# A folded cross-attention and mixture-of-experts kernel: gate columns inside the values, tables beside attention steps, and the routed row list by 0/1 products

## Chip, core and metric

The kernel runs on one core of a Trainium2 chip, in one launch. The metric is device time in microseconds. The engines are named PE (matrix products), ACT, DVE, POOL and SP; SP, ACT and POOL also issue DMAs, and PEld is PE's loading of the stationary operand.

## What is computed

Four batches of 1024 tokens of 256 features attend to 154 context rows each (one head, layer norm ahead of it, residual after it). Then comes a layer norm, a shared feed-forward block (256 to 1024 to 256, silu) and eight experts of the same shape, of which each token takes its two best by a linear gate, with softmax weights over the two.

```python
scores = einsum('bqd,bkd->bqk', qp, kp) * scale
ctx = einsum('bqk,bkd->bqd', softmax(scores), vp)
x = x + einsum('bqd,ed->bqe', ctx, Wo) + bo
...
shared = silu(x_flat @ shared_w1.T) @ shared_w2.T
top_k_gates, top_k_idx = top_k(x_flat @ gate_w.T, 2)
gates = zeros((T, 8)).at[arange(T)[:, None], top_k_idx].set(softmax(top_k_gates))
selected = einsum('ted,te->td', expert_out, gates)   # expert_out: each expert's silu MLP
x = x + shared + selected                            # x_flat is the layer norm of x
```

## The kernel before

Every engine has its own program and waits on semaphores; the order of the work is written out by hand. The program has four stages.

**Set-up.** SP issues the loads: context, four attention weights, six small vectors, four pieces of x (one per batch), then the first three raw halves of feed-forward weights. PE folds the attention weights into two matrices, `fa` (for the scores) and `fc` (for the values), and makes tables for each of the four batches: scores (L641), bias (L647) and values (L653). The gate logits ride along in attention as nine more columns (eight experts and a mean). Their part of the values is made apart: L663 to L676 fold the gate into `fcg`, and 32 matrix products of nine columns (L684) make the columns of all batches. ACT moves tables to SBUF, DVE moves the values (L1102) and those columns (L1115). DVE also takes the moments of all 32 tiles of 128 tokens (L1140) and turns them into reciprocal deviations in a chain of 15 operations over all tiles (`first_norm`).

**Attention**, steps i = 0 to 32. Step i transposes x of tile i (L700), makes scores of tile i-1 (L710), transposes the probabilities of i-2 (L719) and multiplies the values for i-3 (L728). DVE adds the bias and finds the minimum, and adds the result to x four steps later. PE's scores of tile i wait until DVE has copied the gate columns of tile i-1 out of PSUM (`sg_done`). POOL makes the rows of the second norm (`second_norm`, L508 to L515), SP stores them to DRAM (`store_rows`, L391) as f16 pairs of high and low part. From step 2 on, PE also transposes raw weights ("banks" of 512 columns, L746; 72 in all, 8 per matrix pair, 4 per half), and ACT (`weight_high`, L998) and DVE (`weight_low`, L1192) write them as scaled f16 pairs. The scale of a half is a power of two from the sum of squares of that half: ACT squares and adds in two pieces (L911) at banks 1 and 2 of the half before, DVE adds the two (`norm`, L1160), PE sums over partitions with a matrix of ones right behind bank 3 (`sum_squares`, L756), DVE takes the exponent (`scale`).

**Shared beats.** Feed-forward tiles of 256 tokens; a tile is four beats of 12 up (L796) and 12 down (L812) products. ACT and DVE work on the hidden values between them (L1057, L1062, L1503). Twelve shared tiles, beats 0 to 47, run while the last 64 banks are made and DVE routes the tokens: `choose` in beats 2 to 5, `count` on PE in beat 8, `places` in 9 to 11, `split_places` in 12 and 13, `tile_weights` in 15 to 18, the exponential of the gates on ACT in beat 9 (with two table loads). A token's two choices each get a slot in a list ordered by expert. POOL then scatters 64 times 128 pairs (row number, gate) to that slot in DRAM (L524), SP reads the list back (L442), PE turns it (L848), and DVE writes `tok` and `yrow`, the row numbers to gather and to add to (`slot_tokens`). The junk rows of unused slots come from a list filled before.

SP's program has one queue. In each beat it stores two rows of the second norm, and at the first beat of a tile it issues the transposed loads of the next tile (`rows_in_order`, L404), in that order of the program; the last eight rows need DVE's last Newton steps, three in each of beats 4 to 7.

**Routed tiles.** 36 tiles of gathered tokens (71 halves of 128): POOL gathers rows (L552), SP transposes them (L412), PE multiplies with the expert's weights, DVE scales by the gate (L1487), POOL adds the result to a DRAM buffer (L563). The program order on POOL is gather of tile j+2, then adding of tile j. The last four shared tiles follow, while sums are read back and added.

## Time and profile before

| | us |
|---|---|
| median of 3 runs | 741.11 (740.35 to 743.62) |
| the profiled execution, own time | 742.14 |
| its span, first to last instruction | 740.4 |
| busy PE, PEld, DVE, ACT, POOL | 693.7, 608.4, 363.5, 435.7, 316.5 |

The profiled execution's time is its span and 1.7 us around it, and lies 1.0 us above the median. Busy time is the time with at least one instruction at work on the engine; the rest of the span is idle. Windows are stretches from the span's start. The clock is the granted clock of PE as a share of 2.4 GHz: 0.50 is 1.2 GHz.

### The profile page before, as it was taken

Reading aid. Unit: us, or ns where it says so; the run is one execution under the profiler, and the core shown is the slowest. Engines: PE = TensorE matmul, PEld = TensorE weight load, DVE = VectorE, ACT = ScalarE, POOL = GpSimd, SP = SyncE. Lnnn points to the kernel's source line nnn. Section 1 sums busy time; section 2 is a strip of 40 time slices with the busy share of each in tenths; the row PEclk is TensorE's granted clock in tenths of the full one; section 3 lists DMA queues with packets and bytes.
Section 4 is the critical chain, followed back from the end, with each engine's and each line's share of the span. In section 5 each row is a group of like instructions: output and inputs, shape, how many; then the busy total and the mean of one; then the engine's idle time right before and its main releaser. Section 6 shows DMA issues by size and latency. Waiting matters only on the chain.

```text
span 740.4 us, 17298 instructions
## 1 busy us (share of the span) xinstructions
PE 693.7 (94%) x5994; PEld 608.4 (82%) x5994; DVE 363.5 (49%) x852; ACT 435.7 (59%) x774; POOL 316.5 (43%) x320
## 2 busy tenths in 40 slices
PE   5989998887898989799999999999999999999988
PEld 5868887766797978588888888888888888877877
DVE  4447787887765655343333333333333333333374
ACT  2148788785798967355555555555555555555543
POOL 2000478170774752325544554455445544533200
PEclk9799999999999999899999999999999999999999
DMA  8920242443599750224444444444444444453395
GB/s 273 372 75 1 86 115 94 150 136 121 81 151 118 133 77 9 72 46 77 74 79 76 83 70 76 80 80 72 77 75 79 76 76 79 73 63 45 50 294 187
DMA packets 107312, 74.99 MB, mean 101 GB/s; under 512 B 62466, under 2 KB 102273, under 8 KB 107233
## 3 DMA queue, kind: packets, MB, share of 16 engines
q1 hardware_dynamic: 82096, 39.47, 22.5%
q0 software_dynamic: 15680, 18.69, 16.4%
q10 hardware_dynamic: 9456, 15.73, 8.6%
q8 instruction: 55, 0.90, 0.5%
q14 instruction: 25, 0.20, 0.1%
HBM read 38.33 MB, written 22.03 MB: 82 GB/s over the span
## 4 chain that ended last, share of the span: by engine, by line
PE 76%; issue 8%; POOL 5%; DMA 4%; DVE 3%; ACT 3%; SPq 1%; ACTq 0%; POOLq 0%; DVEq 0%
PE bank L796 33%; PE bank L812 33%; POOL wts L508 2%; PE bank L746 2%; POOL wts L513 2%; ACT wts L911 1%; PE bank L653 1%; PE bank L710 1%; DMA ln_rows<-wts 1%; POOL wts L515 1%; PE bank L728 1%; DMA wts<-in_L_xattn_Wo_dram 1%; PE bank L641 1%; DMA stage<-expert_sums 1%; ACT wts L998 1%
## 5 line engine op out<-in xcount | busy, mean ns | idle before, releaser
L796 PE MATMUL bank<-work,wts 128*128 128x256 f16 (+1 forms) x2640 | 314.0, 268 | 12.1 <-DMA work<-stage 4.9
L812 PE MATMUL bank<-wts,work 128*128 (+1 forms) x2472 | 306.6, 274 | 4.9 <-DVE xres L1477 2.7
L796 PEld LDWEIGHTS bank<-work,wts 128*128 (+1 forms) x2640 | 249.0, 98 | 44.5 <-issue 8.5
L1057 ACT ACTIVATE work<-bank,tab 128x512 f32<-128x512 f32 (+1 forms) x220 | 143.7, 659 | 226.4 <-PE bank L796 220.5
L812 PEld LDWEIGHTS bank<-wts,work 128*128 128x128 f16 x2472 | 239.2, 98 | 39.3 <-issue 3.8
L1503 DVE SCALAR_TENSOR_TENSOR work<-work,tab 128x512 f16<-128x512 f32 x192 | 144.4, 752 | 199.5 <-ACT work L1062 199.3
L563 POOL DMA_INDIRECT expert_sums<-stage,yrow x71 | 123.5, 1739 | 185.3 <-DVE stage L1487 164.4
L1062 ACT ACTIVATE work<-work,tab 128x512 f16<-128x512 f32 (+1 forms) x220 | 151.6, 694 | 6.8
L552 POOL DMA_INDIRECT stage<-ln_rows,tok x71 | 70.5, 993 | 37.4 <-issue 21.0
L524 POOL DMA_INDIRECT slot_rows<-tokf,slot_u x64 | 63.5, 992 | 51.3 <-issue 33.9
L508 POOL TENSOR_SCALAR wts<-xres,lgm,rstd 128x256 f32<-128x256 f32 x32 | 19.5, 608 | 103.0 <-DVE rstd L1239 103.0
L1487 DVE TENSOR_SCALAR stage<-bank,tab 128x256 f32<-128x256 f32 x71 | 31.1, 479 | 60.4 <-PE bank L812 60.4
L1192 DVE SCALAR_TENSOR_TENSOR wts<-bank,wscale,wts 128x512 f16<-128x512 f32 x72 | 52.0, 745 | 12.3 <-ACT wts L998 12.3
L998 ACT ACTIVATE wts<-bank,wscale 128x512 f16<-128x512 f32 x72 | 47.1, 681 | 13.0 <-PE bank L746 8.5
L728 PE MATMUL bank<-wts,work 77*128 77x266 f32 x128 | 34.2, 388 | 0.0
L710 PE MATMUL bank<-wts 128*128 128x163 f32 x128 | 24.0, 309 | 1.9 <-ACT wts L969 1.1
L710 PEld LDWEIGHTS bank<-wts 128*128 128x128 f32 x128 | 20.1, 189 | 6.9 <-ACT wts L969 3.1
L728 PEld LDWEIGHTS bank<-wts,work 77*128 77x128 f32 x128 | 21.8, 190 | 2.3
L515 POOL TENSOR_TENSOR wts<-wts 128x256 f16<-128x256 f32 x32 | 22.5, 702 | 2.7
L1508 DVE SCALAR_TENSOR_TENSOR work<-work,tab 128x256 f16<-128x256 f32 x24 | 10.5, 480 | 22.5 <-ACT work L1062 22.5
L969 ACT ACTIVATE wts<-bank 128x256 f32<-128x256 f32 x32 | 12.2, 382 | 11.8 <-PE bank L700 11.6
L1477 DVE SCALAR_TENSOR_TENSOR xres<-bank,tab,xres 128x512 f32<-128x512 f32 x16 | 12.0, 748 | 8.9 <-PE bank L812 8.9
(209 smaller groups left out, 457.0 us busy)
## 6 DMA issues: line engine op xcount, KB each, us to landing
stage<-in_L_ffn_experts_w_dram ACTq DMA_DIRECT2D x6, 1024.0 KB
rout<-in_L_ffn_experts_w_dram ACTq DMA_DIRECT2D x5, 1024.0 KB
xres<-in_x_dram SPq DMA_DIRECT2D x4, 1024.0 KB, 10.6
expert_sums<-wts SPq DMA_DIRECT2D x4, 1024.0 KB, 10.7
ln_rows<-wts SPq DMA_DIRECT2D x32, 128.0 KB, 1.8
wts<-in_L_ffn_experts_w_dram ACTq DMA_DIRECT2D x4, 1024.0 KB
out_dram<-xres SPq DMA_DIRECT2D x16, 256.0 KB, 4.5
rout<-expert_sums SPq DMA_DIRECT2D x8, 256.0 KB, 3.9
```

What stands on the lines that cost most here:

```text
L524: pool.indirect_dma_start(slot_dram, bass.IndirectOffsetOnAxis(slot_u[:, k, i:i + 1], 0), tokf[:, k, i, :], None).then_inc(sm["scat"], 16)
L552: pool.indirect_dma_start(xg[:, j % 2, h, :], None, rows_dram, bass.IndirectOffsetOnAxis(tok[:, 2 * j + h:2 * j + h + 1], 0))\
L563: pool.indirect_dma_start(sum_dram, bass.IndirectOffsetOnAxis(yrow[:, 2 * j + h:2 * j + h + 1], 0), ybuf[:, j % 2, h * D:(h + 1) * D], Non ...
L710: last = pe.matmul(pSC[:, 0:CW], xnT[:, i % 2, k, :], ktn[:, i // JT, k, :], start=(k == 0), stop=(k == 1))
L728: last = pe.matmul(q[:, 0:VW], pT[:, i % 2, r, :], vct[:, i // JT, r, :], start=(r == 0), stop=(r == 1))
L796: last = pe.matmul(pH[g][:, r * R + at:r * R + at + w], w1_part(part, sw, k, c * P, P), xT[tau % 2][:, sx, k, at:at + w], start=first, sto ...
L812: last = pe.matmul(pY[:, h * D:(h + 1) * D], hring[:, g, sh, r * R + h * P:r * R + (h + 1) * P], w2_part(off[h] if isinstance(off, tuple) ...
L998: act.activation(wflat[:, at:at + 512], q[:, :], ACT.Copy, scale=wscale[:, m, t:t + 1]).then_inc(sm["whi"], 1)
L1057: halves(tau, lambda o_, i_, q, c: act.activation(o_, i_, ACT.Silu, scale=tab[:, q, c:c + 1]), sring[:, g % 2, :], pH[g][:, :], 0).then_in ...
L1062: halves(tau, lambda o_, i_, q, c: act.activation(o_, i_, ACT.Copy, scale=tab[:, q, c:c + 1]), hring[:, g, 0, :], sring[:, g % 2, :], 1).t ...
L1192: dve.scalar_tensor_tensor(out=wflat[:, at + KD * HID:at + KD * HID + 512], in0=q[:, :], scalar=wscale[:, m, t:t + 1], in1=wflat[:, at:at ...
L1503: last = dve.scalar_tensor_tensor(out=hring[:, g, 1, :], in0=sring[:, g % 2, :], scalar=tab[:, 1, c:c + 1], in1=hring[:, g, 0, :], op0=ALU ...
```

## The change

- **Set-up.** The gate fold is put into the last nine columns of `fc` and of the bias `cbs`, so that values tables have 265 columns and come in two halves (`va`, `vb`); the 32 products of L684 are gone. Only the tables of batch 0 are made ahead of attention. Those of batches 1 to 3 are made in attention steps 2, 3, 4, 6; 7, 8, 10, 11; and 18, 19, 21, 22, in bank 7. Only eight moments and a norm over eight tiles come first; the other 24 moments go to steps 0 to 7, and the norm of 24 tiles to step 7. Wq and Wk, then Wo and Wv are loaded in this order with a semaphore each; the small vectors are loaded from ACT's queue.
- **Sums of squares.** ACT squares at banks 0 and 1 of the half before. DVE's addition is gone; PE adds the two pieces itself with two products.
- **Routing.** Counting moves to beat 6 and `places`, in six parts, to beats 7 to 12, `split_places` to 13 and 14, the exponential to 16, `tile_weights` to 40 to 43. Newton steps of the last rows: six in each of beats 6 and 7. SP's stores begin in beat 4.
- **Row list.** The 64 scatters, the buffer's fill and the read-back are gone. For each of the 64 (tile, choice) columns, a 0/1 matrix "slot is lane n of its block" (128 columns) is the stationary operand and a matrix with the block marked by tile number and by row (142 columns) the moving one; their products add up to the list. DVE makes the 0/1 matrices in 11 chunks (beats 15, 17, 18, 20, 22, 23, 25, 26, 28, 29, 31), POOL multiplies in the numbers, PE multiplies three beats after each (beats 18 to 34), DVE adds each chunk, and `slot_tokens` follows in beat 35.
- **Gates.** A row in DRAM has 258 floats: the 256 of before and the token's two gates, stored by one DMA in beat 18. Gathered rows bring them along; DVE picks the right one (`row_gates`, two operations for each routed tile), and POOL's gather of tile j+2 also waits for `row_gates` of tile j.
- The last raw half lies in `rout` and not in `stage`.

The diff, cut to its core:

```diff
-        rows_dram = nc.dram_tensor("ln_rows", [NT * P, 2 * D], F16, kind="Internal").ap()
+        ROW = D + 2
+        rows_dram = nc.dram_tensor("ln_rows", [NT * P, ROW], F32, kind="Internal").ap()
         sum_dram = nc.dram_tensor("expert_sums", [NT * P + HALVES * P, D], F32, kind="Internal").ap()
-        slot_dram = nc.dram_tensor("slot_rows", [HALVES * P, 2], F32, kind="Internal").ap()
...
-            return 0 if h == HALF - 1 else h % 3
+            return 1 if h == HALF - 1 else (1, 0, 2)[h % 3]
...
-        GATE = 9
-        CHOOSE, COUNT, PLACES, SPLIT, TILES = 2, 8, 9, 12, 15
+        CHOOSE, COUNT, PLACES, SPLIT, TILES = 2, 6, 7, 13, 40
+        NORMS, STORES = COUNT, BANKS
+        GATE = SPLIT + 3
+        GATES_OUT = GATE + 2
+        LIST0 = SPLIT + 5
...
+            n, beats = LIST0, []
+            for c in range(CHUNKS):
+                n = max(n, LIST0 + 8 * c // 5)
+                while bank_shared(n):
+                    n += 1
+                beats.append(n)
+                n += 1
...
+        MADE = [n - 3 for n in LIST]
+        LISTED = LIST[-1] + 1
...
+        MOMENTS = {0: 4, 1: 4, 2: 4, 3: 4, 4: 2, 5: 2, 6: 2, 7: 2}
...
+        for b, steps in ((1, (2, 3, 4, 6)), (2, (7, 8, 10, 11)), (3, (18, 19, 21, 22))):
+            for i, kind in zip(steps, ("k", "bias", "va", "vb")):
+                BY_STEP[i] = (kind, b)
+                KINDS.append((kind, b))
...
+            for t, w, name in ((rawq, Wq, "wq_in"), (rawk, Wk, "wk_in")):
+                sp.dma_start(t, w.rearrange("(p c) d -> p c d", c=2)).then_inc(sm[name], 16)
+            sp.dma_start(rawo, Wo.rearrange("(c p) d -> p c d", p=P)).then_inc(sm["wo_in"], 16)
+            sp.dma_start(rawv, Wv.rearrange("(p c) d -> p c d", c=2)).then_inc(sm["wv_in"], 16)
...
                 sp.wait_ge(sm["z_lo"], z + 1)
-                sp.dma_start(rows_dram[z * P:(z + 1) * P, :], zrow[:, z % 4, :]).then_inc(rows_st[z % 4], 16)
...
-            sp.wait_ge(sm["scat"], 16 * 2 * NT)
-            sp.wait_ge(sm["z_done"], NT)
-            sp.wait_ge(sm["places_ready"], 1)
-            sp.dma_start(slot_rows, slot_dram.rearrange("(j p) a -> j (p a)", p=P)).then_inc(sm["slot_in"], 16)
+                if n >= STORES:
+                    for z in range(stored, min(stored + 2, NT)):
+                        store_rows(z)
+                    stored = min(stored + 2, NT)
+                if n == GATES_OUT:
+                    sp.wait_ge(sm["gate_done"], 2)
+                    sp.dma_start(rows_dram.rearrange("(i p) c -> p i c", p=P)[:, :, D:ROW],
+                                 gates[:, :, :]).then_inc(sm["gate_st"], 16)
...
-                scatter(q)
+            for z in range(done, NT):
+                second_norm(z)
+
+            def blocks_of(c):
+
+                qs = picks(c)
+                high, low = (of_block[c % 2][:, 0:len(qs), HALVES * a:HALVES * (a + 1)] for a in range(2))
+                pool.wait_ge(sm["is_block"], c + 1)
+                pool.tensor_tensor(high, low, each(lane[:, 1 + qs[0]:2 + qs[-1]], qs, HALVES), ALU.mult)                    .then_inc(sm["list_step"], 1)
+                pool.wait_ge(sm["list_step"], c + 1)
+                pool.tensor_scalar(low, low, row_no[:, :], 0.0, ALU.mult, ALU.add).then_inc(sm["of_block_ready"], 1)
+
+            pool.wait_ge(sm["const_ready"], CONSTANTS)
+            pool.wait_ge(sm["places_ready"], 1)
+            pool.iota(no_row, pattern=[[P, HALVES]], base=2 * NT * P + P, channel_multiplier=1,
+                      allow_small_or_imprecise_dtypes=True).then_inc(sm["no_row_ready"], 1)
+            for c in range(CHUNKS):
...
                 if j >= 2:
                     pool.wait_ge(xt_in[j % 2], 32 * ((SH1 + j - 2) // 2 + 1))
+                    pool.wait_ge(sm["gate_read"], j - 1)
...
+            def table_at_step(i):
+
+                if i not in BY_STEP:
+                    return
+                kind, b = BY_STEP[i]
+                tabled[0] = setup_step(kind, b)
+                if summed[0] > 0:
+                    pe.wait_ge(sm["scale_ready"], summed[0])
+                if kind == "k":
+                    scores_table(b)
+                elif kind == "bias":
+                    bias_table(b)
+                else:
+                    values_table(b, ("va", "vb").index(kind))
+
+            scores_table(0)
+            bias_table(0)
...
 
-                pe.wait_ge(sm["norm_ready"], h + 1)
+                summed[0] = h + 1
+                pe.wait_ge(sm["raw_sq"], 2 * h + 2)
                 if h > 0:
                     pe.wait_ge(sm["scale_ready"], h)
+                if listed[0]:
+                    pe.wait_ge(sm["list_read"], listed[0])
+                if tabled[0]:
+                    s_, n_ = evicted(tabled[0])
+                    pe.wait_ge(s_, n_)
                 if h == sums_by(COUNT + 1):
                     pe.wait_ge(sm["count_read"], 1)
-                pe.matmul(pRoute[:, 0:1], ones_b[:, :], norm_b[:, h % 2:h % 2 + 1], start=True, stop=True)\
-                    .then_inc(sm["all_sq"], 1)
+                for j in range(2):
+                    last = pe.matmul(pRoute[:, 0:1], ones_b[:, :], psq[:, h % 2, j:j + 1], start=(j == 0), stop=(j == 1))
+                last.then_inc(sm["all_sq"], 1)
...
+            def list_rows(c):
+
+                pe.wait_ge(sm["in_block_ready"], c + 1)
+                pe.wait_ge(sm["of_block_ready"], c + 1)
+                pe.wait_ge(sm["scale_ready"], summed[0])
+                if c > 0:
+                    pe.wait_ge(sm["list_read"], c)
+                last_pick = len(picks(c)) - 1
+                for t in range(last_pick + 1):
+                    last = pe.matmul(pRoute[:, 0:2 * HALVES], in_block[c % 2][:, t, :], of_block[c % 2][:, t, :],
+                                     start=(t == 0), stop=(t == last_pick))
+                last.then_inc(sm["list_ps"], 1)
+                listed[0] = c + 1
...
+                if n in LIST:
+                    list_rows(LIST.index(n))
...
-                    if k % 4 in (1, 2) and k // 4 + 1 < HALF:
-                        raw_squares((k // 4 + 1) // 2, (k // 4 + 1) % 2, k % 4 - 1)
-
+                    if k % 4 < 2 and k // 4 + 1 < HALF:
...
-            def norm(h):
-
-                dve.wait_ge(sm["raw_sq"], 2 * h + 2)
-                if h >= 2:
-                    dve.wait_ge(sm["all_sq"], h - 1)
-                dve.tensor_tensor(norm_b[:, h % 2:h % 2 + 1], psq[:, h % 2, 0:1], psq[:, h % 2, 1:2], ALU.add)\
-                    .then_inc(sm["norm_ready"], 1)
+            first_norm(0, JT)
...
+                if i in BY_STEP and BY_STEP[i][0] in ("va", "vb"):
+                    kind, b = BY_STEP[i]
+                    values_to_sbuf(b, ("va", "vb").index(kind))
+                lo = JT + sum(MOMENTS.get(q, 0) for q in range(i))
+                for t in range(lo, lo + MOMENTS.get(i, 0)):
+                    last = row_moments(t)
+                    if t == NT - 1:
+                        link(last)
+                        first_norm(JT, NT)
 
...
+                if NORMS <= n < NORMS + 2:
+                    for q in range(6 * (n - NORMS), min(6 * (n - NORMS) + 6, 11)):
                         newton(LAST_GROUP, q)
...
+            def in_blocks(c):
+
+                if c == 0:
+                    dve.wait_ge(sm["const_ready"], CONSTANTS)
+                    dve.wait_ge(sm["places_ready"], 1)
+                if c >= 2:
+                    dve.wait_ge(sm["list_ps"], c - 1)
+                qs = picks(c)
+                mine = slice(qs[0], qs[-1] + 1)
+                dve.tensor_tensor(of_block[c % 2][:, 0:len(qs), HALVES:2 * HALVES], wide(iot[:, :], qs, HALVES),
+                                  each(block_f[:, mine], qs, HALVES), ALU.is_equal).then_inc(sm["is_block"], 1)
+                dve.tensor_tensor(in_block[c % 2][:, 0:len(qs), :], wide(lane[:, :], qs, P),
+                                  each(lane_f[:, mine], qs, P), ALU.is_equal).then_inc(sm["in_block_ready"], 1)
+
+            def add_found(c):
+
+                dve.wait_ge(sm["list_ps"], c + 1)
+                if c == 0:
+                    dve.tensor_copy(found, pRoute[:, 0:2 * HALVES]).then_inc(sm["list_read"], 1)
+                    return
+                dve.wait_ge(sm["list_read"], c)
+                dve.tensor_tensor(found, found, pRoute[:, 0:2 * HALVES], ALU.add).then_inc(sm["list_read"], 1)
...
+                link(dve.scalar_tensor_tensor(out=low, in0=high, scalar=float(P), in1=low, op0=ALU.mult, op1=ALU.add))
+                link(dve.scalar_tensor_tensor(out=no_row, in0=high, scalar=0.0, in1=no_row,
+                                              op0=ALU.is_equal, op1=ALU.mult))
+                link(dve.tensor_tensor(low, low, no_row, ALU.add))
+                link(dve.tensor_scalar(low, low, -float(P), None, ALU.add))
+                second = high
+                link(dve.tensor_scalar(second, low, float(NT * P), None, ALU.is_ge))
+                link(dve.tensor_copy(yrow[:, :], low))
                 dve.tensor_scalar(tok[:, :], yrow[:, :], NT * P - 1, None, ALU.bitwise_and)\
...
+            def row_gates(tau):
+
+                j = tau - SH1
+                at, n_ = 2 * j, len(parts(tau))
+                dve.wait_ge(rows_in[j % 2], 32 * (j // 2) + 16 * n_)
+                link(dve.tensor_tensor(picked[:, j % 2, 0:n_, :], xg[:, j % 2, 0:n_, D:ROW], choice[:, at:at + n_, :],
+                                       ALU.mult))
+                dve.tensor_reduce(tab[:, 2, 1 + at:1 + at + n_], picked[:, j % 2, 0:n_, :], AX.X, ALU.add)\
+                    .then_inc(sm["gate_read"], 1)
```

## Rows read from the trace of the kernel before

**Rows 1.** page, part 1: busy time, share of the span, instructions
```profile
PE 693.7 (94%) x5994; PEld 608.4 (82%) x5994; DVE 363.5 (49%) x852; ACT 435.7 (59%) x774; POOL 316.5 (43%) x320
```

**Rows 2.** windows: us from:to, length, busy PE, PEld, DVE, ACT, POOL, clock, DMA, GB/s
```profile
29.70:39.60 9.90, 9.88 (x51) 8.96 (x52) 0.38 (x2) 0.73 (x2) 0.00 (x0) 0.52 1.09 383
47.80:63.30 15.50, 13.95 (x86) 11.63 (x87) 9.54 (x38) 10.53 (x31) 0.00 (x0) 1.00 0.01 2
63.30:116.80 53.50, 52.59 (x326) 45.75 (x325) 43.79 (x190) 42.47 (x135) 25.77 (x48) 1.00 0.28 87
116.76:291.12 174.36, 153.04 (x1341) 135.09 (x1339) 117.64 (x270) 138.94 (x230) 92.82 (x112) 0.97 0.56 108
200.00:220.00 20.00, 19.97 (x185) 18.31 (x186) 12.92 (x29) 18.13 (x30) 15.19 (x16) 1.00 0.97 128
```

**Rows 3.** waits of PE: us in total, times, longest
```profile
PE bank L756 <- DVE norm_b L1160: 12.6, 7, 2.8
PE bank L796 <- DMA work<-stage: 4.9, 1, 4.9
PE bank L796 <- DMA work<-ln_rows: 4.9, 1, 4.9
PE bank L603 <- issue: 1.4, 1, 1.4
```

**Rows 4.** timeline of PE, end of the set-up: start us, us, what
```profile
29.72 4.30 PE L684 MATMUL bank<-wts 128*77 128x9 f32 x32 [0.37 <-ACT wts L959]
33.87 2.40 PE L641 MATMUL bank<-wts 128*128 128x154 f32 x8
41.45 1.89 PE L653 MATMUL bank<-wts 128*77 128x256 f32 x8
47.81 0.41 PE L700 MATMUL bank<-identf,xres 128*128 128x128 f32 x2 [1.17 <-DVE wts L1102]
```

**Rows 5.** timeline of DVE: eight moments in the set-up
```profile
13.28 2.71 DVE L1140 BATCH_NORM_STATS2 stats<-xres 128x6 f32<-128x256 f32 x8 [1.15 <-DMA xres<-in_x_dram]
```

**Rows 6.** groups of DVE by form: busy us, mean ns
```profile
L1133 DVE TENSOR_TENSOR nt_a<-nt_a,nt_v 128x32 f32<-128x32 f32 x3 | 0.6, 192 | 0.1
...
L1393 DVE TENSOR_TENSOR work<-iot,esm 128x568 bf16<-128x568 f32 x1 | 0.8, 750 | 0.0
```

**Rows 7.** timeline of PE around three falls of its clock
```profile
162.91 2.72 PE L796 MATMUL bank<-work,wts 128*128 128x256 f16 x12
172.69 2.74 PE L796 MATMUL bank<-work,wts 128*128 128x256 f16 x12 [4.87 <-DMA work<-ln_rows]
304.22 2.74 PE L796 MATMUL bank<-work,wts 128*128 128x256 f16 x12 [4.89 <-DMA work<-stage]
```

**Rows 8.** groups by form: busy us, mean ns
```profile
L796 PE MATMUL bank<-work,wts 128*128 128x128 f16 x336 | 26.7, 222 | 2.4 <-issue 2.3
```

**Rows 9.** timeline, one beat with routing work
```profile
153.77 1.47 PE L796 MATMUL bank<-work,wts 128*128 128x256 f16 x12
158.86 1.28 ACT L1035 ACT_TABLE_LOAD   x1
159.23 0.69 DVE L1336 COPY wts<-bank 128x512 f32<-128x512 f32 x1
```

**Rows 10.** page, part 3: DMA queues, packets, MB, share of 16 engines
```profile
q1 hardware_dynamic: 82096, 39.47, 22.5%
q0 software_dynamic: 15680, 18.69, 16.4%
```

**Rows 11.** timelines of POOL and PE: a gather and the tile that uses it
```profile
329.00 0.98 POOL L552 DMA_INDIRECT stage<-ln_rows,tok  x1 [0.30 <-issue]
...
337.97 1.47 PE L796 MATMUL bank<-work,wts 128*128 128x256 f16 x12
```

**Rows 12.** chain of waits ahead of the first routed tile
```profile
297.56 2.73 DMA stage<-ln_rows,tok
```

**Rows 13.** page, part 5: the adding of results
```profile
L563 POOL DMA_INDIRECT expert_sums<-stage,yrow x71 | 123.5, 1739 | 185.3 <-DVE stage L1487 164.4
```

427 lines of the change are left out of this document (211 added, 216 removed).

## The prediction, made before the result was known

> **What bounds the kernel now.** I read the page first: PE is busy 94% of the span [rows 1], so time goes only where PE works less, sooner, or waits less. The windows by stage come next [rows 2]. In the set-up one stretch of 9.9 us ran at a clock of 0.52. In attention PE was busy 52.6 of 53.5 us, but only 13.95 of 15.5 in its first eight steps, where DVE was busy 9.5. The 44 beats that make weights took 174.4 us with PE busy 153.0. A clean stretch of them (200 to 220) shows PE full and ACT at 18.1 of 20: ACT is a close second. PE's waits [rows 3] name three removable causes: sums of squares behind DVE's addition (12.6 us, seven times), the rows of tile 3 (4.9), and the first gathered rows (4.9). The routed stage in between has none.
>
> **Set-up.** Tables of batches 1 to 3 take from 33.87 to the start of attention at 47.81 [rows 4]: 13.9 less the 1.2 of that wait, which stays, is 12.8 us. The 32 gate products take 4.3; their wait for ACT (0.4) passes to batch 0's values. PE waited 1.4 before the transposes of Wo [rows 3]; with Wo third in the queue, and the centring of Wq no longer behind all four loads, I take 1.1 (between 0 and 1.4). Against that stands the clock. It fell at about 29 us, behind the small gate folds, which stay. If it falls again, batch 0's values (1.89 at full clock) take 1.9 more, which I count; the ends are 0 and 5.1, half of the 10 us stretch. Attention then starts 12.8 + 4.3 + 1.1 - 1.9 = **16.3 us** earlier.
>
> **Attention, steps 0 to 7.** DVE gets 24 moments of 2.71 / 8 = 0.34 us [rows 5], 8.1 in all; a chain of 15 operations of 0.19 [rows 6] plus some 0.03 each of semaphore, 3.4, all in step 7; and two evictions of values of about 0.45 (between 0.19 and 0.75 [rows 6]), 0.9. With its 9.5 this is 21.9 us of work in what were 15.5. PE's scores wait for DVE's copy of the tile before, so PE can't run ahead of the chain in step 7. DVE becomes the bound: between 6.4 us more (DVE never idle) and 8.6 (strictly step by step); I take 7.0. PE's own tables would cost less there. One batch takes 3.3 us: from 41.45 to the end at 46.64 are two values tables and one of each other kind, 5.2, less 1.89. The batch 1 tables and the scores table of batch 2 (1.2) make 4.5, hidden in the 7.0. ACT's evictions (under 1 us a batch) hide in its idle time.
>
> **Steps 8 to 32.** PE is full here, so the other tables, 2 x 3.3 - 1.2, cost 5.4 us in full. Both stages together: 16.3 - 7.0 - 5.4 = **3.9 us gained**.
>
> **Beats 0 to 43.** Saved: the 12.6 us of waits for DVE's addition, since squares come one bank earlier and PE reads them itself; the 4.9 for tile 3's rows, since SP's transposes of tile 3 now precede the stores of the last eight rows in its program (POOL still needs some 17 us for these; tile 4's transposes are now behind them and have about 2 us to spare); and the clock. Its mean of 0.97 over 174 us [rows 2] means 5.2 us lost at most; 12 products that show 1.5 us elsewhere [rows 9] show 2.7 behind the waits [rows 7]; I take 4.4. Sum 21.9.
> Added, in this order:
> - The list: 64 products of 142 columns. The nearest form, 128 columns with a new stationary operand each, is 26.7 / 336 = 0.08 us [rows 8]: 5.1 us (12 products of 256 columns follow each other in 1.3 us, 0.109 each: 3.9 by columns and 7.0 by product are the ends). PE is full, so all of it counts. The second product of each sum: 0.5 (0 to 1.4).
> - A wait that takes the place of the old: the sum behind bank 19 (beat 7) waits until DVE has read the counts. In beat 9 before, DVE began that copy 159.23 - 153.77 = 5.5 us after the beat and took 0.7 [rows 9]; PE comes to the sum 3.1 us after its beat begins, so it waits 3.1. In beat 6 the count itself comes one beat after `choose`, not three: 0.9. Behind the waiting product stand all of PE's next beats, and ACT's scale for the next bank. A fall of the clock after this wait: 1.2 (0 to 1.7).
> - The exponential with two table loads of 1.28 us [rows 9] now meets a busy ACT in beats 16 to 18; of 2.8 us I let PE lose 1.8 at bank 35.
> - DVE's list work. 568 elements take 0.75 us [rows 6], so 426 and 768 take 1.6, and 0.3 to add: 21 us over 11 chunks. DVE was busy 12.9 of 20; in list beats it comes to about 3.4 of 3.5 us. Its work is late by up to 2 us where PE leaves about 1 us for a bank's eviction; I take 3.0 (0 to 8). POOL's two multiplications have three beats, so nothing.
> Sum 15.6; net **6.3 us gained**. The last tables of weights by tile (beats 40 to 43) hide.
>
> **The gate store.** 4096 pieces of 8 bytes go on SP's queue in beat 18, ahead of tile 6's transposes. The hardware queue's packets cost 22.5% x 740 x 16 / 82096 = 32 ns of an engine, the software queue's 124 ns [rows 10]: 8 or 32 us over 16 engines. Tile 6 starts some 19 us after it, transposes deducted. I take the same queue's value, cost nothing; the other end costs 12.5. The Trainium skill ("DMA: Bandwidth & Descriptors", Specifications) says that pieces under 512 bytes are read, modified and written, a rule against this change; by it the dear end would hold. No row here shows such stores.
>
> **Beats 44 to 51.** `tok` is ready in beat 36 and not behind 64 scatters, and gathers start in beat 40 (when `stage` is free), so the 4.9 us wait goes, with the clock's fall behind it [rows 7]: 1.4 and 1.0 over two dozens of products. Late next: the expert scales in beat 47 (four DVE operations of 0.75) delay ACT by 3 us, of which PE sees 0.5. **6.8 us gained**.
>
> **Routed tiles.** `row_gates` adds two small DVE operations a tile, hidden. The gather is closer: the second gather for a tile is issued at 329.00 and the tile starts at 337.97 [rows 11]; from such a gather to PE took 304.22 - 297.56 = 6.7 us [rows 7, 12], so 2.3 us are left. I take rows of 1032 bytes as before, 0. The other end: they cost as much as the adding of rows, 1.74 us [rows 13] instead of 0.98, and 1.5 more to land, 3.0 in all. Since two tiles are under way, the period grows by half of what exceeds 2.3: 0.35 x 35 = 12 us.
>
> **Sum.** 3.9 + 6.3 + 6.8 = 17.0; the profiled execution's 742.1 becomes 725.1, and the median, 1.0 lower, **724 us**.
>
> **Rivals.**
> 1. Everything added is covered: no half clock at the start, PE and not DVE bounds steps 0 to 7 (2.5 us less), none of the new waits (10.0). That is 14.4 less, 710. For it: PE's two-beat lead over ACT and DVE. Against: DVE's 21.9 us of work don't fit.
> 2. DVE and the clock take more: half clock for 10 us (3.2), DVE step by step (1.6), list beats at 8 instead of 3 (5.0): 734. For it: the sparse start of attention follows the gate folds directly.
> 3. Gains are eaten by one transfer: the gate store at its dear end, or the gather at +3.3 us, costs 12.5 to 17: 737 to 741.
> 4. Slower than before: gathers of 1032-byte rows. At +3.3 us the gain is gone; at +3.9, (3.9 - 2.3) / 2 x 35 = 28 us, 752. For it: the chain runs 35 times with only 2.3 us to spare. Against: gathers are small beside their 2.7 us of landing.
>
> **Numbers.** About 0.5% (3.7 us) is what a measurement can tell from no change. The forecast with its own scatter (715 to 733) 0.50; rival 1 0.15; rival 2 0.14; rival 3 0.11; rival 4 0.10. Faster is the first three and 0.79; same is rival 3, 0.11; slower 0.10. The range, 711 to 739, leaves out rival 4 and the edges of rivals 1 and 3.
>
> **What would show it.** Attention's first transposes at about 31.5 us, and a clock of 0.5 before them; PE waits for DVE's `lgm` copy around step 7; no wait of L756's kind for DVE; one wait of about 3 us for `counts` in beat 7; a window over beats 0 to 43 of about 168 us; about 5 us of 142-column products; first routed tile without a wait; tile period 10.5 us. I am wrong if the period is longer, if PE waits for transposes at tile 6, or if attention's first eight steps take under 20 us.

## The result, and the profile after

The changed kernel takes 735.33 us (median of 20 runs, 731.10 to 740.97) beside 740.43 us (20 runs) for the kernel before: a ratio of 0.9935 (0.9916 to 0.9955). It is 0.65% faster, 4.8 us, where 17.0 were forecast. "Faster" holds; 724 us does not, though 735 lies within the range.

The profiled execution took 732.2 us. The page, the windows by stage and the waits of PE answer to [rows 1 to 3]:

```profile
PE 687.4 (94%) x6042; PEld 603.6 (83%) x6042; DVE 390.6 (53%) x964; ACT 435.2 (60%) x775; POOL 279.7 (38%) x278
```

Windows (us from:to, length, busy PE, PEld, DVE, ACT, POOL, clock, DMA, GB/s): attention steps 0 to 7, the other steps, beats 0 to 43, beats 44 to 47:

```profile
26.80:49.30 22.50, 19.75 (x126) 17.04 (x127) 18.40 (x69) 13.75 (x40) 0.00 (x0) 1.00 0.66 228
49.30:109.20 59.90, 57.65 (x349) 50.19 (x347) 46.46 (x201) 41.86 (x134) 25.02 (x47) 0.97 0.26 76
109.20:283.70 174.50, 155.48 (x1395) 136.80 (x1394) 133.87 (x296) 136.75 (x227) 60.92 (x76) 0.97 0.41 111
283.70:294.20 10.50, 10.50 (x98) 9.42 (x97) 5.63 (x12) 5.99 (x9) 0.00 (x0) 1.00 0.10 20
```

Waits of PE (us in total, times, longest):

```profile
PE bank L882 <- DVE xres L1600: 5.6, 4, 2.8
PE bank L808 <- DVE wts L1261: 5.3, 6, 2.3
PE bank L770 <- DVE lgm L1273: 3.0, 2, 1.7
PE bank L882 <- DVE lgm L1286: 2.8, 1, 2.8
PE bank L825 <- DVE work L1473: 2.5, 1, 2.5
PE bank L825 <- DVE wts L1402: 2.4, 1, 2.4
```

The three waits that the forecast counted are gone: no sum waits for an addition by DVE, nothing for tile 3, nothing for the first gathered rows. Attention starts at 26.8 us, 21.0 sooner than before, and its first eight steps take exactly the forecast 22.5 us (15.5 and 7.0).

But beats 0 to 43 take 174.5 us, where about 168 were forecast. That figure itself was too high: the window of 174.4 us in [rows 2] ends at 291.12, the start of beat 45. Beats 0 to 43 ended at 288.50:

```profile
116.76:288.50 171.74, 150.42 (x1317) 132.75 (x1315) 116.20 (x269) 137.18 (x227) 92.82 (x112) 0.97 0.57 109
```

So these beats took 171.7 us before; with the 6.3 us of the forecast they should take 165.4, and they take 2.8 us longer than before. Between beats 17 and 19 the timeline of the changed kernel shows this:

```profile
178.91 0.59 DVE L1464 TENSOR_TENSOR wts<-iot,wts 128x426 bf16<-128x426 f32 x1
179.43 0.95 DVE L1466 TENSOR_TENSOR wts<-lane,wts 128x768 bf16<-128x768 f32 x1
...
181.44 1.05 ACT L990 ACTIVATE wts<-rout 128x1024 bf16<-128x1024 f32 x1
...
182.60 1.28 ACT L1126 ACT_TABLE_LOAD   x1
...
184.14 1.28 ACT L1148 ACT_TABLE_LOAD   x1
...
188.38 0.66 PE L808 MATMUL bank<-identf,wts 128*128 128x128 f32 x4 [2.27 <-DVE wts L1261]
...
191.54 0.19 PE L825 MATMUL bank<-psq,ones_b 128*128 128x1 bf16 x2 [2.50 <-DVE work L1473]
191.60 2.72 PE L866 MATMUL bank<-work,wts 128*128 128x256 f16 x12
```

DVE compares for the list, ACT squares a raw half and then loads two tables for the exponential, PE waits 2.3 us and 2.5 us, and its next twelve products run at half clock. These three beats take 18.8 us (178.89 to 197.72); before they took 10.8 (192.8 to 203.6).

One caution runs through what follows. The two profiled executions differ by 9.9 us, the medians by 5.1: before's own lies 1.7 above its median of 20, after's 3.1 below. With the new set-up, attention starts between 26.4 and 30.5 us in the profiles, and at 42.2 and 45.0 us in two with the set-up of before (47.8 in the profile that I read); the last section shows where they part. So prices are taken from ratios; 0.01 of a ratio is 7.4 us. A difference of two ratios is uncertain by both intervals together, some 2.3 to 4.3 us here. Profiles tell where.

### The profile page after: what moved, and what is told of

Same layout as the page of the kernel before. It is cut to its first block, busy times and chain, and to the rows that moved or that the text cites. A ratio compares the mean times of both kernels' runs of the same rounds, so it can differ in the third digit from the quotient of the medians.

```text
span 730.5 us, 17542 instructions
## 1 busy us (share of the span) xinstructions
PE 687.4 (94%) x6042; PEld 603.6 (83%) x6042; DVE 390.6 (53%) x964; ACT 435.2 (60%) x775; POOL 279.7 (38%) x278
## 4 chain that ended last, share of the span: by engine, by line
PE 72%; DVE 13%; ACT 8%; issue 4%; DMA 3%; SPq 0%; ACTq 0%; DVEq 0%
PE bank L882 31%; PE bank L866 31%; ACT wts L990 2%; DVE wts L1261 2%; PE bank L790 2%; PE bank L770 2%; DVE work L1637 1%; ACT wts L1087 1%; ACT work L1148 1%; ACT work L1153 1%; PE bank L808 1%; PE bank L696 1%; DVE wts L1466 1%; DVE xres L1600 1%; DMA wts<-in_ctx_dram 1%
## 5 line engine op out<-in xcount | busy, mean ns | idle before, releaser
L866 PE MATMUL bank<-work,wts 128*128 128x256 f16 (+1 forms) x2640 | 310.7, 267 | 2.3 <-issue 2.3
L1637 DVE SCALAR_TENSOR_TENSOR work<-work,tab 128x512 f16<-128x512 f32 x192 | 146.5, 763 | 198.7 <-ACT work L1153 198.5
L589 POOL DMA_INDIRECT stage<-ln_rows,tok x71 | 71.5, 1007 | 74.7 <-issue 47.9
L1261 DVE SCALAR_TENSOR_TENSOR wts<-bank,wscale,wts 128x512 f16<-128x512 f32 x72 | 52.0, 744 | 10.9 <-ACT wts L1087 10.9
L569 POOL TENSOR_TENSOR wts<-wts,lane 128x426 bf16<-128x426 bf16 (+1 forms) x11 | 16.5, 1501 | 43.1 <-DVE wts L1464 43.1
L553 POOL TENSOR_TENSOR wts<-wts 128x256 f16<-128x256 f32 x32 | 22.4, 699 | 2.7
L1058 ACT ACTIVATE wts<-bank 128x256 f32<-128x256 f32 x32 | 12.2, 382 | 17.3 <-PE bank L758 17.0
L1642 DVE SCALAR_TENSOR_TENSOR work<-work,tab 128x256 f16<-128x256 f32 x24 | 10.5, 480 | 22.4 <-ACT work L1153 22.4
L551 POOL CAST wts<-wts 128x256 f16<-128x256 f32 x32 | 13.9, 433 | 16.6 <-DMA ln_rows<-wts 14.7
```

What stands on the lines that cost most here:

```text
L589: pool.indirect_dma_start(xg[:, j % 2, h, :], None, rows_dram, bass.IndirectOffsetOnAxis(tok[:, 2 * j + h:2 * j + h + 1], 0))\
L866: last = pe.matmul(pH[g][:, r * R + at:r * R + at + w], w1_part(part, sw, k, c * P, P), xT[tau % 2][:, sx, k, at:at + w], start=first, sto ...
L1261: dve.scalar_tensor_tensor(out=wflat[:, at + KD * HID:at + KD * HID + 512], in0=q[:, :], scalar=wscale[:, m, t:t + 1], in1=wflat[:, at:at ...
L1637: last = dve.scalar_tensor_tensor(out=hring[:, g, 1, :], in0=sring[:, g % 2, :], scalar=tab[:, 1, c:c + 1], in1=hring[:, g, 0, :], op0=ALU ...
```

## Experiments

Theory A: terms stand for themselves and add. Theory B: PE, ACT and DVE run so close that a wait taken away comes back elsewhere. "Kernel before" and "changed kernel" are the bases of the diffs, which are cut to their core.

### Parts of the beats

**b_sums**: the kernel before with the new sums of squares alone.

```diff
+                pe.wait_ge(sm["raw_sq"], 2 * h + 2)
+                for j in range(2):
+                    last = pe.matmul(pRoute[:, 0:1], ones_b[:, :], psq[:, h % 2, j:j + 1], ...)
-                    if k % 4 in (1, 2) and k // 4 + 1 < HALF:
+                    if k % 4 < 2 and k // 4 + 1 < HALF:
```

> The kernel before with only the sums of squares changed: squares at banks 0 and 1, DVE's addition gone, two products on PE. Theory A (the waits for DVE's addition are a cost of their own): the 12.6 us of PE's waits go and half of the clock losses with them, so 12 to 14 us less, ratio 0.981 to 0.984. Theory B (in these beats PE, ACT and DVE stand close together, and a wait that is removed comes back as a wait for the next thing in ACT's or DVE's program): 3 to 7 us less, ratio 0.990 to 0.996, with new waits for the scale or for bank evictions in the trace.

**b_both**: b_sums, and SP's stores of rows begin in beat 4.

```diff
+                if n >= BANKS:
                     for z in range(stored, min(stored + 2, NT)):
                         store_rows(z)
```

> The kernel before with the sums changed as in the first run and with SP's stores of the second norm beginning in beat 4, so that tile 3's transposes go ahead of the last eight rows. Theory A: another 4.9 us and a fall of the clock (1.5), ratio about 0.973. Theory B: the wait for tile 3's rows goes, but the later tiles' transposes or DVE's routing work give back half of it: ratio 0.983 to 0.990.

Measured: b_sums 734.50 us, ratio 0.9901 (0.9867 to 0.9935); b_both 732.56, ratio 0.9899 (0.9865 to 0.9933). Both lie in the range of theory B. So the two edits that remove the 12.6 us and the 4.9 us of waits bring 7.5 us together (5.0 to 10.0), and the second of them nothing that shows. It does remove a wait: with the sums alone the one for tile 3's rows had grown from 4.9 to 7.5 us, and in b_both it is gone.

```profile
PE bank L797 <- DMA work<-ln_rows: 7.5, 1, 7.5
```

The windows over beats 0 to 47, first of the kernel before, then of b_both, say where the rest is:

```profile
116.80:304.20 187.40, 161.21 (x1414) 142.20 (x1412) 125.50 (x286) 143.50 (x236) 96.74 (x116) 0.97 0.54 105
```

```profile
113.55:292.80 179.25, 161.12 (x1430) 143.15 (x1428) 122.39 (x271) 141.92 (x236) 97.25 (x116) 0.97 0.47 110
```

PE was idle for 26.2 us before and is for 18.1 in b_both: 17.5 us of waits went, 9.4 came back. Its busy time and its clock of 0.97 are unchanged, so nothing of the clock came back either. The timeline of PE in b_both shows the new places:

```profile
125.28 2.74 PE L814 MATMUL bank<-wts,work 128*128 128x256 f16 x12 [2.84 <-DVE lgm L1219]
...
168.69 0.66 PE L747 MATMUL bank<-identf,stage 128*128 128x128 f32 x4 [3.14 <-DVE wts L1194]
169.18 2.58 PE L798 MATMUL bank<-work,wts 128*128 128x256 f16 x12
...
265.42 1.12 PE L747 MATMUL bank<-identf,rout 128*128 128x128 f32 x4 [2.96 <-DVE wts L1194]
...
292.80 2.74 PE L798 MATMUL bank<-work,wts 128*128 128x256 f16 x12 [4.37 <-DMA work<-stage]
```

The wait at 265 has a cause of its own, in the waits of ACT: squares one bank earlier meet a raw half that has not landed.

```profile
ACT wts L914 <- DMA stage<-in_L_ffn_experts_w_dram: 4.3, 1, 4.3
```

The wait at 168.7 is an old one in a new place. In the kernel before, DVE's addition (L1160) stood behind the first part of `places` in DVE's program, and that is what PE waited 2.8 us for. In b_both the addition is gone, but the exponent of the scale (L1170 to L1176) stands behind the next part of `places` and three operations for the gates: these keep DVE at work from 162.1 to 166.5 us, ACT waits 4.5 us for the scale, and PE 3.1 us for the bank. The kernel before first, then b_both:

```profile
162.55 0.26 DVE L1160 TENSOR_TENSOR norm_b<-psq 128x1 bf16<-128x1 f32 x1
162.86 0.18 PE L756 MATMUL bank<-norm_b,ones_b 128*128 128x1 bf16 x1 [2.82 <-DVE norm_b L1160]
```

```profile
166.53 0.15 DVE L1170 TENSOR_SCALAR ebits<-bank 128x1 int32<-128x1 int32 x1
167.09 1.26 ACT L1001 ACTIVATE wts<-bank,wscale 128x512 f16<-128x512 f32 x2 [4.48 <-DVE wscale L1176]
```

**old_sums**: the changed kernel with the sums of before (b_sums undone).

> The changed kernel with the sums of squares as before: ACT squares at banks 1 and 2, DVE adds the pieces, one product on PE. Theory A: the 12.6 us of waits and some of the 4.4 of clock come back whole: 747 to 752 us, slower than the kernel before. Theory B: the seven waits come back in the waits of PE with 8 to 13 us in sum, but other waits shrink (they have more slack behind them): 738 to 743 us, 3 to 8 us above the changed kernel.

Measured: 746.01 us, ratio 1.0062 (1.0032 to 1.0092), 9.4 us above the changed kernel's ratio. The profile has the wait for DVE's addition five times, 9.6 us in all (1.9 each). This lies between the two theories, above B's 3 to 8 us and below A's 12 to 17. The forecast took 12.6 us of waits off for these edits, and up to 4.4 of clock with them; put into the kernel before they bring 7.3, and taken out of the changed kernel they cost 9.4.

**gate9** and **gate35**: the exponential in beat 9, or in beat 35.

```diff
-        GATE = SPLIT + 3
+        GATE = 9        # gate35: GATE = 35
```

> The changed kernel with the exponential of the gates (two table loads on ACT) in beat 9 instead of 16, the gate store two beats later as it was. Theory A (the two waits of 2.3 and 2.5 us at beats 18 and 19 and the clock's fall behind them come from the table loads): they go, 4 to 7 us less than the changed kernel, ratio to the kernel before about 0.985 to 0.988. Theory B (they come from DVE's list work): no change beyond 1 us, ratio 0.992 to 0.995, and the waits stay.

> The changed kernel with the exponential in beat 35, behind the list, and the gate store in 37. If its two table loads (1.28 us each) cost by meeting list work in beats 16 to 18: as cheap as in beat 9, where it saved 0.65%: 730 to 732 us. If they cost wherever ACT makes weights: nothing is saved, 734 to 737.

**count8**: the count, `places`, `split_places` and with them the list two beats later; the exponential stays in beat 16.

```diff
-        CHOOSE, COUNT, PLACES, SPLIT, TILES = 2, 6, 7, 13, 40
-        NORMS, STORES = COUNT, BANKS
-        GATE = SPLIT + 3
+        CHOOSE, COUNT, PLACES, SPLIT, TILES = 2, 8, 9, 15, 40
+        NORMS, STORES = 6, BANKS
+        GATE = 16
```

> The changed kernel with the count in beat 8, places from 9, splits in 15 and 16 and the list two beats later; Newton steps and the exponential stay. Theory A (the waits of 1.4 us at the count and 2.4 us at bank 19's sum come from the early count): they shrink to under 1 us together, 2 to 3 us less, ratio about 0.990. Theory B (DVE's routing chain holds PE wherever it stands): waits of the same size at other beats, ratio 0.993 or more.

**both**: count8 with GATE = 9.

> The changed kernel with count in beat 8, places from 9, split_places from 15, list from beat 20 and the exponential in beat 9. Additive terms (theory A): the two edits gained 0.65% and 0.68% alone against the changed kernel, so both together gain 1.3%: ratio to the kernel before 0.980, 725 to 727 us. Shared slack (theory B: PE, ACT and DVE run so close that a wait taken away comes back elsewhere): the second edit gains under half of what it did alone, ratio 0.984 to 0.987, 729 to 731 us. Both: no 2 us waits of PE at beats 17 to 19, wait for counts under 1 us.

| run | median us | ratio (interval) | against the changed kernel |
|---|---|---|---|
| gate9 | 731.35 | 0.9870 (0.9841 to 0.9899) | 4.8 faster |
| gate35 | 733.85 | 0.9887 (0.9841 to 0.9932) | 4.2 faster than `again`, below |
| count8 | 730.89 | 0.9867 (0.9840 to 0.9894) | 5.0 faster |
| both | 728.57 | 0.9820 (0.9789 to 0.9852) | 8.5 faster |

Alone the two edits bring 4.8 and 5.0, together 8.5. The ratio of both, 0.982, lies midway between theory A's 0.980 and the 0.984 where B begins, and its interval holds both, so this run does not decide. count8 alone brought more than the 2 to 3 us that theory A expected, and it is not the price of the count alone, since it also takes the list away from the exponential. Against the profile of the changed kernel it is 3.3 us shorter in beats 6 to 13, where the count is, 3.6 shorter in beats 14 to 19, where the exponential is, and 1.8 longer in beats 20 to 39. The window of gate9 over beats 17 to 19 (second line) beside that of the changed kernel (first) shows what the exponential did there, 6.0 us in these profiles:

```profile
178.89:197.72 18.83, 13.71 (x109) 11.09 (x107) 12.66 (x27) 11.96 (x18) 7.14 (x6) 0.82 0.46 102
```

```profile
184.10:196.90 12.80, 11.23 (x108) 9.90 (x107) 11.77 (x23) 9.04 (x15) 6.69 (x6) 1.00 0.49 154
```

In beat 35 it saves about as much, and beats 17 to 19 take 12.9 us there too (181.85 to 194.71). So it is dear by its place beside the first list work and cheaper elsewhere, though not free: PE waits 1.6 us in beat 37 for a bank behind it. The intervals of gate35 and `again` overlap (up to 0.9932, from 0.9914), so for gate35 the ratio alone does not show the gain.

### The price of the list

**twice_dve**: DVE makes each pair of 0/1 matrices twice. **twice_pe**: PE does each chunk's products twice. **short_list**: the first chunk alone, so most of the list is left out and other rows are computed than asked for; it is a probe and no complete kernel.

```diff
+                n[0] += 2                                   # twice_dve
+                dve.tensor_tensor(of_block[...], ..., ALU.is_equal).then_inc(sm["dchain"], 1)
+                dve.tensor_tensor(in_block[...], ..., ALU.is_equal).then_inc(sm["dchain"], 1)
+                dve.wait_ge(sm["dchain"], n[0])
```
```diff
+                for again in range(2):                      # twice_pe
                     for t in range(last_pick + 1):
```
```diff
-        CHUNKS = -(-2 * NT // PICKS)                        # short_list
+        CHUNKS = 1
-        LISTED = LIST[-1] + 1
+        LISTED = 35
```

> The changed kernel in which DVE makes every pair of 0/1 matrices twice: 11 times 1.54 us more, 17 us in all, in beats 15 to 31. If DVE's list work has cover (it was busy 51.3 of 66.2 us in beats 20 to 38, 14.9 left): under 3 us slower than the changed kernel, 735 to 738. If DVE is what sets the pace of list beats (my term of 3.0 us, and theory B): 8 to 17 us slower, 743 to 752, with waits of PE for DVE's copies of weights and for the added list.

> The changed kernel with all 64 products of the list done twice: 64 more of 142 columns, 0.08 to 0.09 us each, 5.1 to 5.8 us. If PE is full where they stand, as the prediction has it: 4.5 to 6 us slower than the changed kernel, 740 to 742. If DVE sets the pace of the list beats: PE has idle time beside them and the time grows by under 2.5 us, 735 to 738.

> The changed kernel with the first of the 11 chunks of the list alone; DVE, POOL and PE leave out the other ten, so most slots count as unused and gather and add junk rows, in the same number of transfers. By the forecast's terms the list costs 8.1 us, ten elevenths of it 7.4: 727 to 729 us. If DVE sets the pace of list beats (17.0 us more of its work cost 16.4), the 18.4 us that its first copy takes, with the additions, cost nearly as much: 719 to 723 us. In both the three beats behind beat 16 still lose by the exponential.

**again**: the changed kernel itself, beside short_list, gate35 and both_moments.

> The changed kernel itself once more, so that the others of this call have it beside them: 0.9935 of the kernel before, within 0.002, 735 to 736 us.

Measured: twice_dve 752.38 us, ratio 1.0157 (1.0128 to 1.0186), 16.4 us above the changed kernel for 16.5 us more of DVE's busy time (407.1 and 390.6 on the two pages). twice_pe 738.77, 0.9967 (0.9943 to 0.9990), 2.4 us (uncertain by 2.3) for 64 products of 0.09 us, 5.8 in all. again 736.44, 0.9944 (0.9914 to 0.9974). short_list 724.11, 0.9774 (0.9725 to 0.9823), 12.6 us below again (uncertain by 4.3), close to what was expected if DVE sets the pace and beyond what the forecast's terms give. So PE has some room beside the list and DVE has none left. The same beats, 20 to 39, first in the changed kernel, then in short_list:

```profile
197.72:270.58 72.86, 69.75 (x666) 63.03 (x664) 55.25 (x111) 59.59 (x98) 19.40 (x16) 1.00 0.38 108
```

```profile
193.90:259.40 65.50, 65.50 (x612) 59.99 (x610) 41.80 (x85) 59.03 (x98) 0.00 (x0) 1.00 0.51 120
```

Ten chunks cost 7.4 us in this stretch: 4.2 of PE's busy time and 3.1 of its idling, near the forecast's 5.1 and 3.0. Without them PE is never idle for 65.5 us. Ahead of that stretch beats 16 to 19 take 19.4 us instead of 21.9 (22.4 in again). The remaining 2.2 us I take for scatter: two profiles of the same kernel, changed kernel and again, reach beat 16 at 175.8 and 179.3 us. DVE's 55.3 of 72.9 us look like room, but its work comes in bursts. The forecast's "3.4 of 3.5 us" for list beats was a mean; in beats 24, 27 and 30 DVE is busy for 4.1, 4.3 and 4.1 us, and these beats take 5.1, 4.4 and 4.1 us.

**both_half**: both, with the compared numbers in bf16.

```diff
-        lane = sb("lane", [P, P], F32)
+        lane = sb("lane", [P, P], BF16)
+        block_f, lane_f = (t.bitcast(BF16)[:, 0:2 * NT] for t in (block_w, lane_w))
```

> The kernel of the run both, in which lane numbers, block numbers and the table of lanes that DVE compares for the 0/1 matrices are bf16 and not f32. Theory D (DVE's time in the list beats lies on the path; doubling it cost 16.4 us for 17.0): whatever the two operations (593 and 951 ns in the changed kernel) lose, times 11, is gained as far as waits of PE are left there (7.1 us in beats 12 to 32 of both); if they halve, 8.5 us less DVE work and 3 to 6 us gained, 722 to 726 us. Rival: an operation's time goes by elements and not by type: 593 and 951 ns stay and so does the time, 727 to 730 us.

Measured: 729.58 us, ratio 0.9838 (0.9796 to 0.9880), no difference from both. The groups by form, of the changed kernel first, then of both_half, show why:

```profile
L1466 DVE TENSOR_TENSOR wts<-lane,wts 128x768 bf16<-128x768 f32 x10 | 9.5, 949 | 0.0
L1464 DVE TENSOR_TENSOR wts<-iot,wts 128x426 bf16<-128x426 f32 x10 | 5.9, 591 | 0.0
```

```profile
L1467 DVE TENSOR_TENSOR wts<-lane,wts 128x768 bf16<-128x768 bf16 x10 | 9.5, 950 | 0.0
L1465 DVE TENSOR_TENSOR wts<-lane,wts 128x426 bf16<-128x426 bf16 x10 | 5.9, 590 | 0.0
```

Each duration is the same to 1 ns, as the rival said. One of the two operands is a single number repeated 128 or 71 times, a step of 0; the Trainium skill ("VectorE: DVE Perf Modes", Mode 2×_1P) asks for a step of one besides a 16-bit type before two elements go in a cycle. The rows agree with that, though no run here has such a comparison without the repeated operand.

### Tables and moments beside attention

**tables_first**: tables of batches 1 to 3 ahead of attention. **moments_first**: all moments and the norm over 32 tiles ahead of it. **all_first**: both, but with the factors of the bias table behind all 32 moments.

```diff
+        KINDS += [(kind, b) for b in range(1, B) for kind in ("k", "bias", "va", "vb")]   # tables_first
         AT_ONCE = len(KINDS)
         BY_STEP = {}
-        for b, steps in ((1, (2, 3, 4, 6)), (2, (7, 8, 10, 11)), (3, (18, 19, 21, 22))):
```
```diff
-        MOMENTS = {0: 4, 1: 4, 2: 4, 3: 4, 4: 2, 5: 2, 6: 2, 7: 2}                        # moments_first
+        MOMENTS = {}
+            for i in range(JT, NT):
+                last = row_moments(i)
             link(last)
-            first_norm(0, JT)
+            first_norm(0, NT)
```

> The changed kernel with the tables of all batches, all 32 moments and the norm over 32 tiles ahead of attention again; gate columns stay within the folded values, loads in the new order. By the sum of the prediction moving them saved 12.8 in the set-up and cost 12.4 in attention, so within 1.5 us of the changed kernel: 734 to 737 us, attention starts at 39 to 41 us and takes 69 to 70. Rival: the long run of table products meets half clock as before (10 us of it), start at 43 to 45, 739 to 741 us. Second rival: moments beside attention are cheap and only tables cost: 737 to 738.

> The changed kernel with the tables of batches 1 to 3 ahead of attention again, moments and the norm of 24 tiles still beside it. By the prediction's terms: set-up longer by 12.8 less what the products with 265 columns take more, attention shorter only by what PE gave (5.4 in steps 8 to 32) and by 0 to 2.5 in steps 0 to 7, where DVE stays the bound: 5 to 7 us slower than the changed kernel, 740 to 742. Rival (PE, not DVE, bounds steps 0 to 7): attention is shorter by all of the tables' 10 us, within 2.5 us of the changed kernel.

> The changed kernel with all 32 moments and the norm over 32 tiles ahead of attention (the factors for the bias table are still made behind the first eight, as in the kernel before), tables still beside it. If DVE bounds steps 0 to 7: those get shorter by 2.5 us or more, attention starts 2 to 4 us later, since the values of batch 0 wait for DVE's chain: within 1.5 us of the changed kernel, and the waits of PE for the copy of the logits (3.0 us) go. Rival: DVE had room in attention: nothing is gained there, 2 to 4 us slower, 738 to 740.

Measured: all_first 740.49 us, ratio 0.9988 (0.9965 to 1.0010); tables_first 739.57, 0.9997 (0.9970 to 1.0024), 4.6 us above the changed kernel; moments_first 731.28, 0.9888 (0.9842 to 0.9935), 3.5 us below it. all_first did not test what it was meant to: PE waited 6.7 us for those factors, which stood behind the moments. The other two did. Moving the tables pays, by a little less than the 5 to 7 us expected. Moving the moments seems to cost: in the profile of moments_first attention starts 2.2 us later and takes 78.8 us instead of 82.4, a net 1.4 us, and the 3.5 by ratios is uncertain by 3.8. Windows over attention, tables_first first, then moments_first:

```profile
37.50:115.20 77.70, 70.86 (x413) 61.66 (x413) 62.85 (x266) 53.93 (x166) 25.63 (x48) 0.93 0.24 73
```

```profile
29.00:107.80 78.80, 77.28 (x472) 68.02 (x473) 54.85 (x231) 54.94 (x171) 25.76 (x48) 0.96 0.36 114
```

Without the moments PE is busy 77.3 of 78.8 us. Without the tables but with the moments it idles for 6.8 us, and its mean clock is 0.93.

**both_moments**: both with the moments first.

> The kernel of the run both with all moments and the norm over 32 tiles ahead of attention, as in moments_first. If its gain adds to that of both (0.982): the moments beside attention cost 2.5 to 3.5 us, so 725 to 727 us, ratio 0.978 to 0.980. Rival: the two gains overlap, since both come from DVE, or the gain of moments_first was scatter: 728 to 730 us, ratio 0.982 to 0.985.

Measured: 727.44 us, ratio 0.9808 (0.9766 to 0.9850): 0.9 us below both, which the intervals can't tell from nothing. It lies between what was expected if the gains add and if they overlap.

### All of the change but the routing

**hybrid**: the kernel before with the change's set-up, tables and moments beside attention, sums of squares and later stores; list by scatters, count in beat 8, exponential in beat 9. **hybrid_moments**: the same, moments first.

```diff
 # routing of before kept:
         GATE = 9
         CHOOSE, COUNT, PLACES, SPLIT, TILES = 2, 8, 9, 12, 15
 # taken from the change:
+        MOMENTS = {0: 4, 1: 4, 2: 4, 3: 4, 4: 2, 5: 2, 6: 2, 7: 2}
+        for b, steps in ((1, (2, 3, 4, 6)), (2, (7, 8, 10, 11)), (3, (18, 19, 21, 22))):
+                pe.wait_ge(sm["raw_sq"], 2 * h + 2)
+                if n >= BANKS:
```

> The kernel before with the change's set-up, tables and moments beside attention, sums of squares and later stores, but with its own routing: count in beat 8, exponential in beat 9, 64 scatters, read-back, wait for the first gathered rows. If the new routing costs more than it brings (list 12 to 13.5, exponential 4.8, count 5.0 against two waits of 4.9 and a clock fall): faster than the changed kernel, 727 to 731 us, ratio 0.981 to 0.987. If it pays for itself: slower than the changed kernel, 738 us or more.

> The kernel hybrid with all 32 moments and the norm over 32 tiles ahead of attention. If what moments cost beside attention adds: 2.5 to 3.5 us faster than hybrid, 724 to 728 us. If the gain of moments_first was scatter: the same as hybrid within 1 us.

Measured: hybrid 725.91 us, ratio 0.9788 (0.9754 to 0.9822); hybrid_moments 725.14, 0.9770 (0.9738 to 0.9802). Both are faster than the changed kernel, by 10.9 and 12.2 us, and are the fastest complete kernels here; hybrid is a little faster than even the first theory had it. What moments first adds is 1.3 us, below what was expected and within the intervals. The waits of PE in hybrid show what the scatters cost it, 4.5 us for the read-back and 1.6 for the first gathered rows:

```profile
PE bank L764 <- DVE wts L1209: 6.6, 5, 3.1
...
PE bank L874 <- DMA lgm<-slot_rows: 4.5, 1, 4.5
...
PE bank L822 <- DMA work<-stage: 1.6, 1, 1.6
```

## Why the forecast was wrong, step by step

| step of the forecast | forecast, us | measured, us | from |
|---|---|---|---|
| set-up and attention | +3.9 | +8.2 | hybrid less b_both |
| beats, "Saved" (12.6 + 4.9 + 4.4), less 0.5 for the second products | +21.4 | +7.5 | b_both |
| list, count, exponential, DVE's lateness (15.1), against beats 44 to 51 (6.8) | -8.3 | -10.9 | changed kernel less hybrid |
| sum | +17.0 | +4.8 | |

The rows are uncertain by some 3.6, 2.5 and 2.9 us; they add up to 4.8 because they are differences along one chain of kernels. Only the second row misses by far more than that: of the 12.2 us between forecast and result it makes 13.9, the third 2.6 more, and the first takes 4.3 off.

**The step that failed** is the sum "Saved" in beats 0 to 43. It took each removed wait at its full length and added a clock recovery: 21.9 us. b_both measured 7.5 us for the same edits, old_sums 9.4 for the sums alone. The waits themselves did go, since none of them is there. But of the 17.5 us of removed idling, 9.4 came back, 7.2 of them behind DVE's copies of weights (1.2 us before, 8.4 in b_both) and most of the rest behind `lgm` in beat 2 and the addition to x, and the clock fell elsewhere (0.97 in both windows). The two longest of the new waits have their causes in the trace: the one at 168.7 us is DVE's `places`, which had already been behind the 2.8 us wait for the addition, and the one at 265 us a raw half that had not landed. The forecast had named DVE's addition as the cause, where part of the cause was DVE's work ahead of it, which stayed. That PE's lead over ACT and DVE is in general too short to keep what a wait gives back is how I read the rest; it is not shown. The overlap that the forecast assumed, everything else of ACT and DVE hidden once the addition is gone, is what it had wrong: it called ACT at 18.1 of 20 us a close second and then let no wait pass to it. The window with a beat too many is no term of this sum; only the 168 us and the mean clock rest on it.

Rival 2 has nearly the right time, 734 us, mostly by terms that did not hold: no 10 us of half clock came before attention, and its first steps took no more than forecast. Its third term, more for the list beats, is partly borne out. That is luck. Rival 1 is out: the new waits are there, and DVE bounds the first steps. The result lies within the stated range of 711 to 739 only because that range was wide.

**Set-up.** Attention starts 21.0 us earlier in the profiles, not 16.3. The forecast charged 1.9 for half clock before attention, and the clock did fall there for 3.4 us. But the same set-up as before reached attention 2.8 and 5.6 us sooner in b_both and b_sums than in the profile that I read, with clocks of 0.67 and 0.86 in the stretch where [rows 2] has 0.52. So part of the 21.0 is the draw of one profile, and the forecast's sum took every term of the set-up from that one late execution. By ratios set-up and attention together bring 8.2 us, uncertain by 3.6. The profiles say less: beat 0 starts at 110.8, 113.6 and 116.8 us in the three with the set-up of before, and between 108.4 and 115.4 in the twelve that have that of the change in full, with 110.6 in the middle. The middle values are 3.0 us apart. So whether the forecast's 3.9 was too small stays open.

**Attention.** Right. Steps 0 to 7 took 22.5 us, DVE's copy of the logits was waited for (3.0 us), and the later steps lost 6.4 (5.4 forecast). moments_first confirms that DVE's moments hold PE up there; that they are better made ahead of attention is likely (3.5, 0.9 and 1.3 us in three pairs of runs, none of them clear of its interval).

**Terms of the routing.** The count behind its bank waited 2.4 us in beat 7 (3.1 forecast), and one beat earlier 1.4 us "issue" (0.9); with the clock 5.2 were forecast. No run has this term by itself: the 5.0 of count8 hold some of the exponential's price too, and 3.3 us of its gain lie in the beats of the count. The exponential was put at 1.8 and cost 4.8 more than in beat 9: its loads meet ACT's squares and DVE's first comparisons, and the wait that follows is followed by half clock. PE's list products take 5.8 us in all (5.1 forecast); DVE's lateness was right for beats 20 to 39 and too small ahead of them. These terms add to more than the measured 10.9 and what beats 44 to 51 gave, presumably because they share beats 16 to 19.

**Beats 44 to 51 and the routed tiles.** Beats 44 to 47 take 10.5 us instead of 15.7, and beats 44 to 51 22.6 instead of 28.5, a gain of 5.9 where 6.8 were forecast. The first routed tile starts without a wait for gathered rows; one of 1.5 us for DVE's addition to x follows. The tile period is 10.5 us (316.83, 327.33), and a gather of 1032-byte rows takes 1007 ns to issue, beside 993 for the 1024-byte rows of before (means of 71):

```profile
317.04 1.02 POOL L589 DMA_INDIRECT stage<-ln_rows,tok  x1 [0.30 <-issue]
...
327.33 1.47 PE L866 MATMUL bank<-work,wts 128*128 128x256 f16 x12
```

So rivals 3 and 4 are out: PE waits neither for the gate store nor for the gathers.

**The new routing as a whole** loses against the old one by 10.9 us. What it removes is cheap to have otherwise: tile 3's rows are there in b_both by the later start of the stores, and in hybrid PE waits 1.6 us for the first gathered rows and 4.5 for the read-back. Most of the loss is repaired by the two edits of both (0.9820 beside 0.9788 for hybrid). Whether a list with less work for DVE would turn the rest is open.

## What to carry to other kernels

Before a removed wait is priced at its length, look at what the engine that was waited for does next, and what the others need from it: 17.5 us of removed waits brought 7.5 here, and one wait of 2.8 us came back as one of 3.1 behind the same DVE work. Check a window's ends against the beats that it is said to cover: the one of the forecast had a beat too many. Doubling one engine's share of a new piece (twice_dve, twice_pe) tells in two runs which engine pays for it, which the shares of busy time did not (76% for DVE, 96% for PE).
